# Dense attention stage: key blocks of the attention product taken in pairs, front work placed anew, GpSimd operations cut into tiles

## What was changed

`attend` runs in even entries alone, for the two key blocks that are six and five entries behind, and ahead of `turn_prob`. The tables that place query/key products, values, transposes, projections, residuals, layer norm, exponentials and ELU are rewritten, and the order of the uses of the two PSUM banks with them; in an entry that has both, query/key products now come before values. On GpSimd the gate, the mask and the bias of the residual are done in four operations of a tile each, each with a step of its own semaphore, and the first two blends come before the mask.

```diff
-        self.gate_done = steps("gate_done", 1)
+        self.gate_done = steps("gate_done", NT)
-        self.mask_done = steps("mask_done", 1)
+        self.mask_done = steps("mask_done", NT)
 def half_gate(pool, le, b):
-    pool.tensor_scalar(le.gate[:, :, :], le.gate[:, :, :], 0.5, 0.5, ALU.mult, ALU.add
-                       ).then_inc(le.gate_done.sem, 1)
+    for t in range(NT):
+        pool.tensor_scalar(le.gate[:, t], le.gate[:, t], 0.5, 0.5, ALU.mult, ALU.add).then_inc(le.gate_done.sem, 1)
 def blend(pool, le, b, t):
-    if t == 0:
-        pool.wait_ge(le.gate_done.sem, le.gate_done.done(b, 1))
+    pool.wait_ge(le.gate_done.sem, le.gate_done.done(b, t + 1))
...
-            + [(("qk", n), (qk_hi, 2 * n + 2), (qk_lo, 2 * n + 2)) for n in range(2 * (APAIRS - 1))]
-            + [(("v", t), (v_done, t + 1)) for t in range(NT)]
-            + [(("qk", n), (qk_hi, 2 * n + 2), (qk_lo, 2 * n + 2)) for n in range(2 * (APAIRS - 1), 2 * APAIRS)]
+            + [(("qk", n), (qk_hi, 2 * n + 2), (qk_lo, 2 * n + 2)) for n in range(4)]
+            + [(("v", t), (v_done, t + 1)) for t in range(3)]
+            + [(("qk", n), (qk_hi, 2 * n + 2), (qk_lo, 2 * n + 2)) for n in range(4, 6)]
+            + [(("v", 3), (v_done, 4))]
...
-        V_AT = {2: (0, 1), 3: (2, 3)}
-        OWN_QK_AT = {0: (2,), 1: (3,), 4: (4,), 5: (5,)}
-        NEXT_QK_AT = {8: (0,), 9: (1,)}
+        V_AT = {2: (0,), 3: (1, 2), 5: (3,)}
+        OWN_QK_AT = {1: (2, 3), 4: (4,), 5: (5,)}
+        NEXT_QK_AT = {9: (0, 1)}
         TRANSPOSE_AT = {6: (0, 1), 7: (2,)}
-        PROJECT_AT = {6: 0, 7: 1, 10: 2, 11: 3}
-        RESIDUAL_AT = {7: 0, 8: 1, 11: 2}
-        LAST_RESIDUAL_AT = {11: 3}
+        PROJECT_AT = {7: 0, 8: 1, 10: 2, 11: 3}
+        RESIDUAL_AT = {8: 0, 9: 1}
+        LAST_RESIDUAL_AT = {10: 2, 11: 3}
-        STATS_AT = {0: (0, 1), 2: (2, 3)}
-        SHIFT_AT = 3
-        NORM_AT = {4: (0, 1), 5: (2, 3)}
-        SHARE_AT = {1: (0, 1), 2: (2, 3)}
-        EXP_AT = (2, 3, 5, 6)
-        ELU_AT = (3, 4, 6, 7)
+        STATS_AT = {0: (0, 1), 1: (2, 3)}
+        SHIFT_AT = 2
+        NORM_AT = {3: (0, 1), 4: (2, 3)}
+        SHARE_AT = {1: (0, 1, 2, 3)}
+        EXP_AT = {3: (0, 1), 5: (2,), 8: (3,)}
+        ELU_AT = {4: (0, 1), 6: (2,), 9: (3,)}
...
-                pool.tensor_scalar(mask[f.parity][:, :, :], le.adj8[:, :, :], -NEG, NEG, ALU.mult, ALU.add
-                                   ).then_inc(mask_done.sem, 1)
+                for t in range(NT):
+                    pool.tensor_scalar(mask[f.parity][:, t], le.adj8[:, t], -NEG, NEG, ALU.mult, ALU.add
+                                       ).then_inc(mask_done.sem, 1)
...
-                    pool.tensor_tensor(res[:, :, :], res[:, :, :], bf_all[:, :].unsqueeze(1).broadcast_to([P, NT, D]),
-                                       ALU.add).then_inc(res_biased.sem, 1)
+                    pool.sem_inc(alone_pool, 1)
+                    for t in range(NT):
+                        pool.tensor_tensor(res[:, t], res[:, t], bf_all[:, :], ALU.add).then_inc(res_biased.sem, 1)
+                if pre is not None:
+                    blend(pool, le, pre, 0)
+                    blend(pool, le, pre, 1)
                 if f is not None:
                     make_mask(f)
                 if pre is not None:
-                    for t in range(NT):
-                        blend(pool, le, pre, t)
+                    blend(pool, le, pre, 2)
+                    blend(pool, le, pre, 3)
                     add_guest(pool, le, pre)
...
                     if att is not None:
                         scores(att, e)
+                    if e % 2 == 0:
+                        for lag in (NT + 2, NT + 1):
+                            entry = entry_at(att, tail, e, lag)
+                            if entry is not None:
+                                attend(*entry)
                     entry = entry_at(att, tail, e, NT)
                     if entry is not None:
                         turn_prob(*entry)
-                    entry = entry_at(att, tail, e, NT + 1)
-                    if entry is not None:
-                        attend(*entry)
                     if tail is not None and e in PROJECT_AT:
                         project(tail, PROJECT_AT[e])
                     if att is not None:
+                        for n in OWN_QK_AT.get(e, ()):
+                            front_qk(att, n)
                         for t in V_AT.get(e, ()):
                             values(att, t)
-                        for n in OWN_QK_AT.get(e, ()):
-                            front_qk(att, n)
```

More of the change, by code:

```diff
@@ L1329, in dense_phase @@
         res_in = Steps(sem("res_in"), 16)
-        res_biased = steps("res_biased", 1)
+        res_biased = steps("res_biased", NT)
         out_stored = Steps(sem("out_stored"), 16)
@@ L1585, in slot @@
                             lone_share(act, le, pre, t)
-                        if e in EXP_AT:
-                            exponential(act, le, pre, EXP_AT.index(e))
+                        for t in EXP_AT.get(e, ()):
+                            exponential(act, le, pre, t)
                     if f is not None and e in NORM_AT:
@@ L1733, in row_max @@
                 if e == 0:
-                    dve.wait_ge(mask_done.sem, mask_done.done(b, 1))
+                    dve.wait_ge(mask_done.sem, mask_done.done(b, NT))
                 dve.wait_ge(probT_ready.sem, probT_ready.done(b, 8 * (g - 1)))
@@ L1773, in residual @@
                 dve.wait_ge(f_ready.sem, f_ready.done(b, t + 1))
-                dve.wait_ge(res_biased.sem, res_biased.done(b, 1))
+                dve.wait_ge(res_biased.sem, res_biased.done(b, t + 1))
                 dve.tensor_tensor(res[:, t], ps_m[:, 0:D], res[:, t], ALU.add).then_inc(res_done.sem, 1)
@@ L1806, in slot @@
                             norm_shift(dve, le, f)
-                    if pre is not None and e in ELU_AT:
-                        elu(dve, le, pre, ELU_AT.index(e))
+                    if pre is not None:
+                        for t in ELU_AT.get(e, ()):
+                            elu(dve, le, pre, t)
                     if tail is not None and e in LAST_RESIDUAL_AT:
```

## The program it belongs to

```python
h = jnp.maximum(_layernorm(x, axis=-1), 0.0)
x = x + _L0_gnn_ref(h, adj, ...)      # 12 heads; ELU; gate * feat + (1 - gate) * h
h = jnp.maximum(_layernorm(x, axis=-1), 0.0)
x = x + _L1_gnn_ref(h, ..., adj)

# _L1_gnn_ref
q = _heads(seq_inputs @ Wq + bq)
k = _heads(seq_inputs @ Wk + bk)
v = _heads(seq_inputs @ Wv + bv)
scores = jnp.einsum('bhqd,bhkd->bhqk', q, k) / np.sqrt(HEAD_SIZE)
probs = jax.nn.softmax(scores + bias, axis=-1)
ctx = jnp.einsum('bhqk,bhkd->bhqd', probs, v)
return ctx.transpose(0, 2, 1, 3).reshape(...) @ Wf + bf
```

## Where the time went without the edit

| | |
|---|---|
| median of 3 runs | 1899.35 us (1898.21 to 1902.37) |
| profiled execution | 1899.63 us, span 1897.1 us |
| TensorE busy (products) | 1803.0 us, 95% |
| VectorE busy | 1539.0 us, 81% |
| ScalarE busy | 1104.7 us, 58% |
| GpSimd busy | 535.7 us, 28% |
| chain that ended last | TensorE 85%, VectorE 5%, issue 4%, ScalarE 4%, DMA 2% |
| granted TensorE clock, mean | 0.989 |

### One profiled run, no edit

One profiled execution on the slowest core, in us unless ns is written; L12 is line 12 of the kernel. 1 busy time (PEld: TensorE's weight loads), 2 busy tenths in 40 slices (PEclk: granted clock), 3 DMA queues, 4 the chain that ended last, 5 costly groups with the idle time before them and its releaser, 6 DMA issues.

```text
span 1897.1 us, 30015 instructions
## 1 busy us (share of the span) xinstructions
PE 1803.0 (95%) x9360; PEld 1180.0 (62%) x9360; DVE 1539.0 (81%) x2973; ACT 1104.7 (58%) x2488; POOL 535.7 (28%) x478
## 2 busy tenths in 40 slices
PE   4999999999999999978899999999999999999996
PEld 3555555555555555536567776777777767776774
DVE  3788899999998998867688878887888788878763
ACT  4444555454454544527576766776677667766652
POOL 0000011111111011005435543554355435543100
PEclk9999999999999999989999999999999999999999
DMA  3333534334353333323342343234323432343021
GB/s 91 123 140 140 194 140 141 140 140 157 140 205 119 130 142 126 131 95 115 116 138 75 121 150 131 81 120 151 126 86 119 153 115 92 124 153 95 23 65 63
DMA packets 110832, 232.79 MB, mean 123 GB/s; under 512 B 11650, under 2 KB 73620, under 8 KB 110676
## 3 DMA queue, kind: packets, MB, share of 16 engines
q1 hardware_dynamic: 93396, 205.31, 31.3%
q10 hardware_dynamic: 17280, 25.58, 4.9%
HBM read 154.32 MB, written 63.95 MB: 115 GB/s over the span
## 4 chain that ended last, share of the span: by engine, by line
PE 85%; DVE 5%; issue 4%; ACT 4%; DMA 2%; POOL 0%; ACTq 0%; SPq 0%; DVEq 0%; POOLq 0%
PE g_ps_o L1096 18%; PE a_ps_f L1605 16%; PE a_ps_o L1672 10%; PE g_ps_f L987 9%; PE a_ps_p L1659 9%; PE a_ps_m L1605 6%; PE a_ps_s L1648 4%; PE a_ps_s L1649 4%; DVE g_prob L1225 3%; PE g_ps_t L1069 3%; PE g_ps_f L1048 2%; DMA a_rdn_all<-rdn_rows_scratch 1%; PE a_ps_f L1612 1%; PE g_ps_f L995 1%; ACT g_thT L865 1%
## 5 line engine op out<-in xcount | busy, mean ns | idle before, releaser
L1225 DVE SCALAR_TENSOR_TENSOR g_prob<-g_g_all,g_qb,g_adjT 128x512 f32<-128x512 f32 x768 | 539.8, 774 | 61.5 <-PE g_ps_o L1096 60.3
L1096 PE MATMUL g_ps_o<-g_prob,g_h 128*33 128x512 f32 x1536 | 377.9, 605 | 8.7 <-DVE g_prob L1225 8.7
L1737 DVE CUSTOM_DVE_ANT_0 a_prob<-a_ps_s,a_mask 128x512 f32<-128x512 f32 x384 | 250.0, 688 | 154.6 <-PE a_ps_s L1649 153.1
L1542 ACT ACTIVATE a_prob<-a_prob,a_neg_max 128x512 f32<-128x512 f32 x384 | 274.5, 716 | 161.8 <-DVE a_neg_max L1737 159.8
L1096 PEld LDWEIGHTS g_ps_o<-g_prob,g_h 128*33 128x33 f32 x1536 | 89.1, 111 | 238.3 <-issue 157.5
L1672 PE MATMUL a_ps_o<-a_probT,a_v 128*64 128x512 f32 x768 | 207.0, 618 | 0.7 <-DVE a_context L1762 0.7
L1659 PE MATMUL a_ps_p<-a_ident,a_prob 128*128 128x128 f32 x1536 | 202.3, 274 | 0.7 <-ACT a_probT L1548 0.5
L1659 PEld LDWEIGHTS a_ps_p<-a_ident,a_prob 128*128 128x128 f32 x1536 | 179.2, 141 | 31.8 <-ACT a_probT L1548 4.4
L770 POOL TENSOR_TENSOR g_rstd<-g_mv,a_minus_half 128x4 f32<-128x4 f32 x16 | 19.3, 1205 | 631.4 <-DVE g_mv L1145 616.1
L398 ACT ACTIVATE a_half<-a_ps_f,a_b_cols 64x512 fp32r<-64x512 f32 x192 | 131.1, 683 | 91.4 <-PE a_ps_f L1605 86.6
L1648 PE MATMUL a_ps_s<-a_half,a_half 128*128 128x512 f32 x384 | 154.9, 404 | 10.0 <-DMA a_half<-a_half 6.3
(11 more groups left out here) (153 smaller groups left out, 3656.6 us busy)
## 6 DMA issues: line engine op xcount, KB each, us to landing
g_g_all<-g_rows_scratch SPq DMA_DIRECT2D x96, 512.0 KB, 5.9
raw_scratch<-g_raw SPq DMA_DIRECT2D x16, 794.0 KB, 3.5
a_raw<-raw_scratch SPq DMA_DIRECT2D x16, 794.0 KB, 6.2
g_xin<-x SPq DMA_DIRECT2D x16, 768.0 KB, 6.4
h_scratch<-g_h SPq DMA_DIRECT2D x16, 768.0 KB, 3.4
gate_scratch<-g_gate SPq DMA_DIRECT2D x16, 768.0 KB, 5.7
a_gate<-gate_scratch SPq DMA_DIRECT2D x16, 768.0 KB, 8.5
a_h<-h_scratch SPq DMA_DIRECT2D x16, 768.0 KB, 9.9
```

Of the source, the lines that this page charges most:

```text
L1096: pe.matmul(ps_o[pr % 2][64 * a:64 * a + GE + 1, :], h2[att.parity][:, m, h], prob[:, n % 8], start=m == 0, stop=m == NT - 1).then_inc(pro ...
L1225: dve.scalar_tensor_tensor(out=prob[:, n % 8], in0=g_all[:, g_slot(b, pr) + a], scalar=qb[p][:, m, h:h + 1], in1=adjT[p][:, m], op0=ALU.ma ...
L1542: act.activation(tile, tile, ACT.Exp, bias=neg_max[:, h, t:t + 1], scale=-1.0, accum_out=den[:, h, t:t + 1]).then_inc(exp_done.sem, 1)
L1737: dve.tensor_tensor_reduce(out=prob[:, prob_slot(b, g, t, a)], in0=ps_s[a][:, :], in1=mask[b.parity][:, t], scale=-1.0 / AE ** 0.5, scalar ...
```

## Measured

The kernel now needs 1.3% more time.

The changed kernel takes 1924.13 us (median of 4; 1921.5 to 1926.98) against 1898.78 us before: a ratio of 1.013 (95% interval 1.0108 to 1.0153). It is slower by 1.3%, and the forecast was 1880 us. The profiled execution has a span of 1925.2 us, 28.1 us more than before.

The account below looks back on a forecast made before the run. The prediction took TensorE to bound the dense stage: about 0.9 us from fewer hand-overs plus half of 0.7 us idle gave 1.25 us a slot, 19 us over 15 slots, so 1880 us, range 1864 to 1900.

Parts of the forecast that it names:

- That TensorE's stream sets the pace: Dense stage: TensorE is busy 197.81 of 200 us, so only its own stream can shorten a slot, if no result comes later.
- the prediction's counter-case: Value tiles 0 and 3: VectorE clears their banks late, TensorE waits some 2 us a slot, 1910 us; slower given 0.15.
- the sum of the forecast: Per slot: about 0.9 us from fewer hand-overs plus half of 0.7 us idle, 1.25 us; over 15 full slots 19 us.
- a pair of ELU tiles: Entry 4, on VectorE: two ELU tiles at once, named as a point against the gain, with no size given.
- The saving of 1.25 us a slot: TensorE's stream: fewer hand-overs between unlike blocks, about 0.9 us, plus half of 0.7 us idle time a slot.
- the 0.11 us that the prediction took: TensorE's cost of one hand-over between unlike blocks, from first projection product 0.45 us against second 0.34 us.
- GpSimd's shorter operations: GpSimd's operations in tiles and the order of its work: claimed off TensorE's path, given nothing.
- idle for "issue": TensorE's 4.3 us idle ahead of layer-norm transposes, part of 0.7 us a slot, of which half was counted as gone.

## Looking back

### Why the prediction was wrong

The forecast was 1880 us, faster by 1%; measured were 1924.13 us, slower by 1.3%.

**The main cause.** The new placing makes TensorE wait twice in each slot for a PSUM bank that isn't read out yet: 3.0 us on average ahead of value tile 0 and 1.54 us ahead of value tile 3, 52.9 us in the 800 us from 1000 to 1800 us. In 8 of 12 slots the granted clock fell to its lower level behind the first, and a slot took 67.1 us on average where one without that took 65.0 us. The price is about 6 us a slot against a saving of 3 us, so that 63.54 us became 66.39 us. With query/key product 2 put back to entry 0 and the second ELU tile put one entry later, the lower clock went, the first wait gave way to one of 1.6 us ahead of probability transposes, the second fell to 1.0 us, and the kernel took 1886.87 us, 37 us less, with all else as in the change.

**That TensorE's stream sets the pace, and that only a late result can hurt: right.** So was the direction of the prediction's counter-case, in which VectorE is late with the banks of value tiles 0 and 3 and TensorE waits some 2 us a slot, 1910 us in all; it waits 4.6 us.

**The step that failed is the sum of the forecast.** It held the saving against no wait at all for these two banks, although the same text named them, two operations of 0.749 us behind two row maxima, and a pair of ELU tiles. In place of nothing the runs show 3.0 and 1.54 us a slot, and 1.3 us more, on average, at the lower clock. Counting one entry through would have shown the second: from the end of the transposes in entry 4 VectorE does a copy, the context, four ELU operations, two row maxima and a read-out, while TensorE has only two query/key products, scores and transposes until value tile 3. The wait is 1.54 us in slot after slot.

**Three things were left out of the counter-case.** ScalarE stands in the same path: four share operations in entry 1 wait some 2.2 us for rows from DMA ahead of the read-out that value tile 0 needs. With the shares put one entry later that wait fell from 3.0 us to between 1.7 and 2.5 us, 1.9 us on average; so ScalarE makes a smaller part. (That kernel took 1962.54 us, since the layer norm's shift on VectorE then waited for GpSimd, 45.4 us in 11 waits.) The greater part lies in the nearness of the banks and in VectorE's order: the tables also moved the layer-norm statistics of two tiles into entry 1, 1.8 us of work ahead of the row maxima that stand before the read-out. No run moved the statistics back, so what they cost alone isn't shown. And the lower clock had no term: the slots with it took 2.1 us more on average than those without it.

**The saving of 1.25 us a slot was too small: by subtraction it is 3 us.** A slot of the changed kernel at full clock, less its two waits, would take 60.5 us against 63.54 us before; the slots of the kernel of 1886.87 us, 63.27 us less waits of 2.6 us, give 60.7 us. A change from one kind of block to another doesn't always cost the 0.11 us that the prediction took. Eight attention products in a row take 1.87 us where two blocks of 1.01 us took 2.02 us, and the transposes 0.80 to 0.85 us in place of 0.97 us: 0.35 us for each two entries with 0.09 us more ahead of the attention products, 2.1 us a slot. The rest is near the 0.7 us that GpSimd's tiles gave alone. But with pairing alone under the old tables the kernel took 1899.65 us against 1899.27 us: the projections of odd entries, which came 1 us earlier, waited for the residual sum (20.2 us in 25 waits), and the attention products of entry 6 for VectorE's copy. A saving in the pacing engine's stream is kept only if the others come as much earlier.

**"GpSimd's shorter operations lie off this path; I give them nothing": wrong.** With them alone the kernel took 1889.24 us against 1900.98 us, ratio 0.9941 (0.9927 to 0.9956). What the rows of before called idle for "issue" ahead of the layer-norm transposes (4.3 us, 0.34 to 0.41 us a slot) was a wait for a bank that VectorE read out late, because two of its ELU operations took 2.17 and 2.13 us beside GpSimd's long ones, and 0.56 us each elsewhere in the slot. The Trainium skill says this in SBUF — State Buffer, section "Who interferes with whom": a VectorE instruction with two SBUF inputs and a GpSimd instruction that reads SBUF exclude each other for a whole instruction. The trace agrees: an operation of 0.56 us took 2.17 us beside one of 3.50 us and ended 0.4 us behind it.

The same hold-up sets the second wait of the changed kernel. Over 12 slots the four ELU operations of entry 4 took 2.8 us on average there, 3.9 us with query/key product 2 put back alone, and 5.0 us with the shares an entry later, as more of GpSimd's work fell beside them; the waits ahead of value tile 3 were 1.6, 2.7 and 3.4 us on average.

**What the forecast had no term for, on the other side.** The time up to the first of the steady slots is 8.7 us shorter, and 10.5 us in the kernel of 1886.87 us, whose steady slots are only 0.27 us shorter than before; so its gain over the kernel before is mostly this start. The largest piece is one wait. In the kernel before TensorE stands 6.26 us ahead of the first scores of the second slot, for a transfer of key halves, and the granted clock is 0.51 from 912.4 to 919.3 us. At the same place the changed kernel waits 0.45 us, at full clock, and the kernel of 1886.87 us 0.57 us. With pairing alone and with the tiles alone, both with the old tables, the wait is 7.04 and 6.12 us, so it goes with the tables.

**What stays open.** By difference the new tables cost more than the 25 us that were measured, since the tiles alone give 11.7 us and pairing alone nothing; but the parts don't simply add, and the tables alone weren't tried. Why the transfer of key halves lands earlier with the new tables isn't shown. Nor is it shown why the clock falls behind one wait of 2.87 us and not behind one of 3.13 us.

### What to carry to other kernels

When work of an engine that is busy all the time is placed anew, list for each product the buffer it needs and who frees it, and add up the operations of the freeing engines in order between the two, waits for DMA included; here two to three microseconds behind was a wait in every slot. A wait that is taken away can uncover the next: query/key product 2 put back alone gave 6 us, together with one ELU tile 37 us. And try to split long GpSimd operations that run beside VectorE operations with two SBUF inputs, even when neither engine seems to bound the kernel; here that alone gave 11.7 us.

### What the runs showed of the hardware

An idle time of TensorE of 2.65 to 3.8 us was followed in 8 of 12 slots by the clock's lower level (1.2 GHz of 2.4), for some 6 us of full work in the slot whose wait ends at 1192.4 us; in the other four slots waits of 2.55 to 3.13 us were not. In the kernel of 1886.87 us, whose longest wait in the steady slots is 1.96 us, it never came; in the one with the shares an entry later it came behind a wait of 1.69 us too. So the length of a wait alone doesn't say it. A VectorE operation on two SBUF tensors that takes 0.56 us alone took 2.17 us beside a GpSimd operation of 3.50 us, and 1.12 us beside the same work in four parts. GpSimd's own work took longer in four parts, with VectorE at work beside it: the bias of the residual 4.55 us in place of 3.50 us, the mask 2.72 in place of 2.09 us, the gate 1.94 in place of 1.48 us. How much of that is the splitting itself isn't separated.
